# One operand tile given up for a third product, one cast moved to GpSimd, and the activation tables loaded by hand

## What was changed

The tile XS is gone. Its two taps are computed by two products of WC on XH (the lower half of the weights' partitions is zero there), so the lowest row of taps takes three products instead of two and a tile 16 instead of 15. VectorE's and GpSimd's casts into XS go. ScalarE's cast of the high part into partitions 0 to 63 of XH is made by GpSimd, just ahead of the subtraction that reads it, and GpSimd waits for x itself. ScalarE loads one set of tables by hand at the start, `natural_log_exp_and_others`, and changes it only around the square root, which runs 8 times in the kernel; before, loads stood where the compiler put them.

```diff
-HI = 3
+HI = 2
 LO = 2
+TABLES = "natural_log_exp_and_others"
...
-        WC = sb("WC", [P, 2, P], f32r)
+        WC = sb("WC", [P, 3, P], f32r)
...
-        XS = sb("XS", [P, CR, W], f32r)
...
@@ GpSimd, each piece
-                    lines_s = slice(max(2, q * PSL), q * PSL + PSL)
-                    pool.wait_ge(hi_made, HI * n + 1)
+                    if q % 3 == 0:
+                        pool.wait_ge(x_loaded[q // 3], x_count[b, q // 3])
+                    if b > 0:
+                        pool.wait_ge(sums_made, (b - 1) * TPB + PIECE_FREE[q] + 1)
+                    nc.gpsimd.tensor_copy(XH[0:C, lines], XF[:, lines]).then_inc(lo_made, 1)
+                    pool.wait_ge(lo_made, LO * n + 1)
                     nc.gpsimd.tensor_tensor(XL[0:C, lines], XF[:, lines], XH[0:C, lines].bitcast(f32),
                                             ALU.subtract).then_inc(lo_made, 1)
-                    nc.gpsimd.tensor_copy(XS[0:C, lines_s.start - 2:lines_s.stop - 2], XF[:, lines_s, 0:W]).then_inc(lo_made, 1)
@@ ScalarE
+            nc.scalar.preload_act_table_set(TABLES)
             act.wait_ge(fused_made, 1)
...
                 act.wait_ge(slope_sq, k + 1)
+                nc.scalar.preload_act_table_set("sqrt_and_others")
                 nc.scalar.activation(FEAT[:, 1, :, lo:hi], DX[:, :, 0:hi - lo], ACT.Sqrt).then_inc(slope_done, 1)
+                nc.scalar.preload_act_table_set(TABLES)
...
-                    nc.scalar.activation(XH[0:C, lines], XF[:, lines], ACT.Copy).then_inc(hi_made, 1)
                     nc.scalar.activation(XL[C:P, lines], XF[:, lines], ACT.Copy).then_inc(hi_made, 1)
@@ VectorE
-                                     (WC[0:C, 0:1, cols], 6, banks[1][0:C, 0:C]),
-                                     (WC[C:P, 0:1, cols], 7, banks[1][0:C, C:2 * C]),
-                                     (WC[0:C, 1:2, cols], 8, banks[1][0:C, 2 * C:3 * C])):
+                                     (WC[0:C, :, cols], 6, banks[1][0:C, 0:3 * C])):
...
-                    lines = slice(max(2, q * PSL), q * PSL + PSL)
-                    into = slice(lines.start - 2, lines.stop - 2)
-                    nc.vector.tensor_copy(XS[C:P, into], XF[:, lines, 1:1 + W]).then_inc(right_made, 1)
@@ TensorE, each tile
-                nc.tensor.matmul(acc[:], WC[:, 0], XS[:, o:o + 2], start=False, stop=False)
-                nc.tensor.matmul(acc[:], WC[:, 1], XH[:, o + 2:o + 4, 2:2 + W], start=False,
-                                 stop=True).then_inc(sums_made, 1)
+                for dc in range(3):
+                    last = nc.tensor.matmul(acc[:], WC[:, dc], XH[:, o + 2:o + 4, dc:dc + W], start=False, stop=(dc == 2))
+                last.then_inc(sums_made, 1)
```

More of the change, by code:

```diff
@@ L318, in program @@
         lo_made = sem("lo_made")
-        right_made = sem("right_made")
         sums_made = sem("sums_made")
@@ L441, in load_x @@
                     sp.wait_ge(lo_made, LO * k)
-                    sp.wait_ge(right_made, k)
                 else:
@@ L1102, in main @@
                     pe.wait_ge(lo_made, LO * n)
-                    pe.wait_ge(right_made, n)
                 if m >= 2:
```

## The computation

```python
xg = x.mean(axis=1, keepdims=True)                 # x is (4, 64, 256, 256)
slope = jnp.sqrt(gx * gx + gy * gy + 1e-06)        # gx, gy: Sobel of xg
...
flow_pref_logits = conv(h, tfp_w2, tfp_b2)
cur = flow_pref_logits
for _ in range(3):
    w = jax.nn.softmax(cur, axis=1)
    u = jnp.concatenate([w, flow_pref_logits], axis=1)
    d = lrelu(bn_eval(conv(u, fuc_w1, fuc_b1, pad=1), bn2_g, bn2_b))
    cur = cur + conv(d, fuc_w2, fuc_b2)
final_fw = jax.nn.softmax(cur, axis=1)
convergence = jax.nn.sigmoid(calculate_inflow(final_fw))
entropy = -jnp.sum(final_fw * jnp.log(final_fw + 1e-08), axis=1, keepdims=True) / math.log(8.0)
potential = conv(x, carver_w, carver_b, pad=1)     # 3x3, 64 -> 128 channels
gully, ridge = jnp.split(potential, 2, axis=1)
combined = jnp.concatenate([x, convergence * gully, entropy * ridge], axis=1)
return x + conv(combined, fusion_w, fusion_b)
```

## Baseline

| what | before |
|---|---|
| median of 3 runs | 3415.07 us |
| the profiled execution's own time | 3404.24 us |
| its span | 3402.4 us |
| granted TensorE clock, mean | 0.982 |
| busy PE / DVE / ACT / POOL | 3000.3 / 2602.8 / 2543.1 / 1810.4 us |
| HBM traffic | 102 GB/s over the span |

### Profiler output for the unedited kernel

The page is one execution under the profiler, slowest core; times in us unless marked ns, Lnnn a source line. Parts: engine busy times, 40 slices in busy tenths (PEclk is TensorE's granted clock), DMA queues, the critical chain, the costliest instruction groups (busy, mean ns, idle before and its releaser), DMA issues.

```text
span 3402.4 us, 46981 instructions
## 1 busy us (share of the span) xinstructions
PE 3000.3 (88%) x13504; PEld 2042.6 (60%) x13504; DVE 2602.8 (76%) x4573; ACT 2543.1 (75%) x4079; POOL 1810.4 (53%) x2624
## 2 busy tenths in 40 slices
PE   0567998999989999899989999999998999999888
PEld 0233666666666666666656666666666666666666
DVE  5145778888887888888787788788888887887877
ACT  1357787787878877877877887788788778877775
POOL 4545556555655556555565555555554444444443
PEclk9789999999999999999999999999999999999999
DMA  5313554555545555555555555455544444443564
GB/s 149 99 51 90 123 130 113 131 120 123 130 113 123 129 128 119 121 123 123 127 117 123 127 122 125 115 123 129 128 98 98 110 97 101 108 110 90 113 137 102
DMA packets 282446, 394.38 MB, mean 116 GB/s; under 512 B 32416, under 2 KB 257296, under 8 KB 257520
## 3 DMA queue, kind: packets, MB, share of 16 engines
q1 hardware_dynamic: 280800, 388.82, 48.6%
q10 hardware_dynamic: 1392, 2.55, 0.2%
HBM read 278.84 MB, written 69.21 MB: 102 GB/s over the span
## 4 chain that ended last, share of the span: by engine, by line
PE 28%; ACT 27%; DVE 24%; issue 19%; DMA 1%; POOL 1%; ACTq 1%; SPq 0%; DVEq 0%; POOLq 0%
PE PP L1112 9%; DVE XS L964 5%; PE CP L1047 5%; ACT XH L745 4%; DVE T L876 4%; DVE PX L879 4%; ACT XH L747 4%; PE HP L1061 4%; PE PP L1114 3%; ACT XL L746 3%; DVE D L900 3%; ACT SZ L754 2%; DVE MX L951 2%; ACT WT L760 2%; ACT L766 2%
## 5 line engine op out<-in xcount | busy, mean ns | idle before, releaser
L637 POOL TENSOR_TENSOR XL<-XO,XH 64x774 fp32r<-64x774 f32 x384 | 711.0, 1852 | 1150.8 <-ACT XH L745 730.8
L1112 PE MATMUL PP<-XL,WA 128*128 128x512 f32 x4608 | 1161.4, 396 | 0.0
L1112 PEld LDWEIGHTS PP<-XL,WA 128*128 128x128 f32 x4608 | 872.2, 189 | 193.9 <-issue 1.0
L1047 PE MATMUL CP<-WT,K 128*128 128x512 f32 x1024 | 571.7, 641 | 130.0 <-ACT LC L776 114.2
L937 DVE TENSOR_TENSOR XO<-PX,SZ 64x512 f32<-64x512 f32 x512 | 350.1, 684 | 285.0 <-ACT SZ L754 276.9
L754 ACT ACTIVATE SZ<-PX 64x512 f32<-64x512 f32 x512 | 305.1, 596 | 332.3 <-DVE PX L879 323.3
L1114 PE MATMUL PP<-XH,WB 128*128 128x512 f32 x1536 | 443.5, 397 | 0.0
L876 DVE SCALAR_TENSOR_TENSOR T<-PP,cbias,CB 128x512 f32<-128x512 f32 x512 | 377.8, 738 | 71.5 <-PE PP L1116 61.0
L879 DVE SCALAR_TENSOR_TENSOR PX<-PX,VEC,T 128x512 f32<-128x512 f32 x512 | 388.5, 759 | 18.1
L1047 PEld LDWEIGHTS CP<-WT,K 128*128 128x128 f32 x1024 | 169.9, 192 | 367.7 <-issue 330.6
L760 ACT ACTIVATE WT<-TP 128x512 f32<-128x512 f32 x512 | 306.3, 598 | 63.8 <-PE TP L1093 52.3
(11 more groups left out here) (150 smaller groups left out, 4559.1 us busy)
## 6 DMA issues: line engine op xcount, KB each, us to landing
CB<-ce_maps SPq DMA_DIRECT2D x256, 512.0 KB, 6.5
XO<-in_x SPq DMA_DIRECT2D x120, 576.0 KB, 5.6
out<-XO SPq DMA_DIRECT2D x128, 512.0 KB, 4.4
XC<-in_x SPq DMA_DIRECT2D x112, 512.0 KB, 3.9
HW<-E SPq DMA_DIRECT2D x512, 56.0 KB, 1.9
HW<-E SPq DMA_DIRECT2D x512, 7.5 KB, 2.0
HL<-LE SPq DMA_DIRECT2D x128, 56.0 KB, 1.9
LC<-in_x SPq DMA_DIRECT2D x5, 1024.0 KB, 12.2
```

What stands on the lines that cost most here:

```text
L637: nc.gpsimd.tensor_tensor(XL[0:C, lines], XF[:, lines], XH[0:C, lines].bitcast(f32), ALU.subtract).then_inc(lo_made, 1)
L1047: nc.tensor.matmul(CP[:], K1[:, 1 if tile[0] == "lc" else 0, :], WT[:, n % 2], start=True, stop=True).then_inc(conv_made, 1)
L1112: nc.tensor.matmul(acc[:], WA[:, tap], XL[:, o + dr:o + dr + 2, dc:dc + W], start=(tap == 0), stop=False)
```

## A guess before measuring

Prediction: TensorE sets the pace once four fifths of its waits go. 165 us back against 120 us added gives about 45 us less, with ten more where the pipeline fills: 3360 us, range 3322 to 3418 us.

## Measured

The kernel now needs 4.3% less time.

The changed kernel takes 3267.28 us (median of 4 runs, 3265.5 to 3270.19) against 3414.84 us before: 147.6 us less, a ratio of 0.9569 with a 95% interval of 0.9552 to 0.9585. The predicted range began at 3322 us. One execution of the kernel before took 4280.96 us at a mean granted clock of 0.658; this slow one is in none of the medians.

A forecast was written before the change was run, and what follows sets the result against it.

The forecast's parts named there:

- the main mechanism: TensorE's waits for LC and D, behind casts and table loads, mostly go; TensorE then sets the pace; chance of faster 0.71.
- nearly all: In the steady blocks, what TensorE's work leaves, about 3.3 us a block, is nearly all waiting for ScalarE's LC and D.
- 3.3 us of waits a block: TensorE's time left beside its work in each block of eight tiles, at 92.6% busy.
- four fifths: Expected share of TensorE's 3.3 us a block that goes: 2.65 us a block.
- 165 us over 62 blocks: Total expected back from TensorE's waits at 2.65 us a block, set against 120 us of added products.
- A row that reads 0.99 over 500 us: The granted clock of TensorE in the steady rhythm, read from the profile as 0.99.
- 45.8 us: Length of one block of eight tiles, estimated from 64 blocks between some 470 us and the end.
- Ten more where the pipeline fills: A further gain of ten us where the pipeline fills, on top of about 45 us less.
- 120 us, all on its path: 512 added products at 0.235 us each cost TensorE 120 us, all of it on its path.
- floor of 3330 us: The time expected if all of TensorE's waits went: near 3330 us.
- Nothing is lost: GpSimd trades a cast for one of nearly the same size, pieces made slots ahead of use, so no loss there.

## Review

### Why the prediction was wrong in its size

The main cause: before the change the in-order backlog of ScalarE and VectorE, not TensorE's work, set the length of a block, and the change took that backlog away. With all the relief and without the added product, the kernel takes 3170.09 us, 244.8 us less than before; the product then costs 97.2 us, and the two give the measured 147.6 us. Backlog means here: the two engines take their work strictly in order, so the results that TensorE waits for (LC, which ScalarE reads out, and D, which VectorE and then ScalarE finish) stood behind casts and table loads.

- **The direction and the main mechanism were right.** The prediction said that TensorE waited for LC and D behind table loads and casts, that these waits would go, and that TensorE would then set the pace. From the first tile on, its idle time fell from 224.5 to 23.5 us, and its share of the chain of work that ended last rose from 28% to 88%. Waits for LC and D weren't quite "nearly all": they were 58.4 of 71.5 us of idle time from 1000 to 2000 us, and 3.9 to 4.0 us at each of six places where new features are made (HD, 23.7 us in all) fell to 11.6 us.

- **The step that failed is the size of what comes back.** The prediction took 3.3 us of waits a block, let four fifths go, and had 165 us over 62 blocks. About 260 us came back (the time from the first tile to the last got 139.8 us shorter, with 120 us of work added). Of the 95 us between, 36 are idle time, an estimated 36 what stops hide, 13.7 the clock, and 9 stay open. The 3.3 us counted only time that the profile calls idle. From the first tile on TensorE had 247 stops before and 20 after. The last product ahead of a stop is booked as busy for 0.40 us where the next would have started 0.24 us after it, so each stop hides another 0.16 us, an estimated 36 us for 227 stops. Two blocks of equal work and full clock bear it out: with four stops TensorE was booked busy for 45.78 us, with none for 45.10 us, 0.17 us a stop. The Trainium skill's page "Perfetto Trace Analysis", section "Tensor Engine Instruction (MATMUL, LD_WEIGHTS)", says that the end which the profiler gives for a TensorE instruction is estimated and not measured. This trace fits that: the booked end of a product lies 0.16 us behind the start of the next one where these products follow each other.

- **The clock was left out of the sum.** Behind a stop of 3.89 us, the granted clock averaged 0.57 for 6.8 us, between its levels of 1.2 and 2.4 GHz, and a group of eight products took 1.94 us instead of 1.06. From the first tile on TensorE stood at the lower level for 37.5 us before and for 10.2 us after; half of the difference, an estimated 13.7 us, is gained. A row that reads 0.99 over 500 us looks like nothing, and hides this.

- **Four fifths was too low as well.** Nine tenths of the idle time went (201.0 of 224.5 us). With the table loads by hand alone, the kernel took 3339.41 us, and the waits for LC fell from 90.9 to 27.1 us while those for D stayed at 76.2. Undone one at a time from the changed kernel, the loads cost 62.6 us, ScalarE's cast 44.0 and VectorE's cast 63.8. None of the three is the cause by itself.

- **The block was mismeasured.** The prediction estimated 45.8 us by dividing the time from some 470 us on by 64. Tiles begin at 320 us, and the last blocks are short (down to 33.0 us). Read from the starts of the first products of the blocks, the usual one took 48.9 us. With 15 products and every relief it takes 45.1 us, so 3.8 us a block stood to be gained, and 1.7 to 5.8 us in every eighth.

- **"Ten more where the pipeline fills" did not come.** The start up to the first tile took 319.9 us before and 321.9 us after.

- **"120 us, all on its path" was right for the work, not for the time.** Alone in the kernel before, the sixteenth product cost 36.8 us, as TensorE had waits to fill; in the relieved kernel it cost 97.2 us. A sum of "cost" and "gain" taken from one profile can't show this, because each depends on whether the other is in.

- **The floor of 3330 us was no floor.** It was the span less idle time plus the new work. With stops and clock counted, and the idle time fully gone, the same sum lands some 50 us lower (36 us and 13.7 us), near 3280 us, still 13 us above what was measured.

- **"Nothing is lost" at GpSimd missed.** Its cast takes 829 ns where the old one took 755, and its subtraction now runs at the same time as one of VectorE's. That one, ahead of the exponential, ran beside GpSimd's subtraction 2 times of 192 before and 102 times after, and went from 440 to 1007 ns on average; VectorE's busy time fell by 118.7 us where its cast had been 330.9. With the cast back on ScalarE VectorE's subtraction took 617 ns on average, and the kernel was still 44.0 us slower, so the longer subtraction cost less than the cast on ScalarE. What it costs the changed kernel was not isolated.

### What to carry to other kernels

Where in-order engines hand results to each other in every slot, read the chain of waits for who sets the pace, and don't take the busiest engine's idle time for the gain that is to be had: count its stops and the time at the lower clock too. Read the length of a repeating stage from the starts of one instruction in it, not from the span divided by a count. Work added to an engine that waits anyway is cheap (36.8 us of 120 here), and costs most of its price once the others are relieved (97.2 us).

### What the runs showed of the hardware

GpSimd holds VectorE up more than I had expected. VectorE's and GpSimd's timeline after the change:

```profile
1513.44 1.85 POOL L639 TENSOR_TENSOR XL<-XO,XH 64x774 fp32r<-64x774 f32 x1
1513.67 0.42 DVE L952 TENSOR_REDUCE MX<-CUR 128x32 f32<-128x256 f32 x1
...
1514.12 1.45 DVE L954 TENSOR_TENSOR E<-CUR,MX 128x256 f32<-128x256 f32 x1
```

The reduction, with one input, took its usual 0.42 us beside GpSimd's subtraction. The subtraction on VectorE, with two inputs in SBUF, takes 0.42 us at best; here it ended at 1515.57, 0.28 us after GpSimd's ended at 1515.29. In the changed kernel 69 of the 192 ran beside nothing of GpSimd and took 0.424 to 0.428 us; the 102 beside GpSimd's subtraction took 1.46 us on average and up to 2.09. It matters what runs beside: in the kernel before, 102 ran beside a small copy by GpSimd and still took 0.425 us. Over the kernel, VectorE's lines before and after:

```profile
L953 DVE TENSOR_TENSOR E<-CUR,MX 128x256 f32<-128x256 f32 x192 | 84.5, 440 | 6.6
```

```profile
L954 DVE TENSOR_TENSOR E<-CUR,MX 128x256 f32<-128x256 f32 x192 | 193.3, 1007 | 6.6
L938 DVE TENSOR_TENSOR XO<-PX,SZ 64x512 f32<-64x512 f32 x512 | 350.1, 684 | 115.4 <-ACT SZ L757 106.0
```

The addition that reads one operand from PSUM (PX) kept its 684 ns in both kernels. The Trainium skill's page "SBUF — State Buffer", section "Who interferes with whom", says that a VectorE instruction with two SBUF inputs contends with a GpSimd instruction that reads SBUF, and that one with a single SBUF input doesn't, outside certain modes. The rows of the reduction, the subtraction and the addition agree with it; the 102 subtractions beside a small copy show no hold-up.

The share of the kernel at the lower clock is no simple function of idle time: with the loads by hand alone TensorE idled less than before (162.1 us against 224.5) and was at 1.2 GHz longer (58.0 us against 37.5). Which stops bring the clock down was not isolated.
